# First stage and the head of the second attention worked in batch halves, with fillers and small steps moved

### What does this kernel compute?

```python
# layer 0: depthwise conv, LayerNorm, Gelu, then offsets and a softmaxed mask per point
x1 = depthwise3x3(xn, dw_w) + dw_b
mu = mean(x1, -1); var = mean((x1 - mu) ** 2, -1)
x1 = gelu((x1 - mu) * rsqrt(var + EPS) * ln_g + ln_b)
offset = x1 @ w_off + b_off
mask = softmax((x1 @ w_msk + b_msk).reshape(n, H, W, G, P), axis=-1)
...  # bilinear samples at the offset points, weighted by mask, then @ w_out + b_out
# end of the convolution block
xc = bn(concat([y @ cv3_w, x @ cv2p_w])); xc = where(xc >= 0, xc, 0.1 * xc)
t = hard_swish(bn(xc @ cv4_w))
# second attention (causal, linear), on LayerNorm(t)
q, k, v = split(ln(t) @ W.T + b); q = elu(q) + 1; k = elu(k) + 1
t = t + sum_{s<=t}(q_t . k_s) v_s / (sum_{s<=t} q_t . k_s + 1e-6)
# filter weights, used by the spectral layer
y_soft = softmax(log_weights + gumbel); weights = one_hot(argmax(y_soft)) - y_soft + y_soft
```

### What was edited?

The first stage is worked as two halves of 128x256: centring, square and deviations of both halves, then both Gelus. The order and the banks of the point matmuls change; the bias grid is made by GpSimd; the steps that make the filter weights move from the first stage into steps 10, 14, 20 and 22 of the loop. Thirty fillers stand ahead of the first transposes. The last two convolutions and the second attention's LayerNorm, queries and keys go by halves as well, with fewer fillers; the transposes of the residual come behind the values, an Exp of an unread tile is added between the two halves of the third attention's queries, and four fillers behind its values. The diff, cut:

```diff
+        CENTRE_BANK, VAR_BANK, RSTD_BANK = (3, 2), (4, 4), (5, 3)
+
+        MXY = [(ACC, 0, 1, 0, 2), (X_REP, 1, 2, 0, 1), (Y_REP[1], 1, 2, 1, 1), (Y_REP[0], 3, 1, 0, 2),
+               (S1, 0, 1, 2, 2), (S1 + 1, 1, 2, 2, 1), (S1 + 2, 1, 2, 3, 1), (S1 + 3, 3, 1, 2, 2)]
+        HALF_MXY = len(MXY) // B2
...
+        WEIGHTS_AT = (10, 14, 20, 22)
...
-            sp.dma_start(spec[:], spec_in).then_inc(spec_loaded, 16)
+            sp.dma_start(spec[:, 0:SPEC_HEAD], spec_in[:, 0:SPEC_HEAD]).then_inc(spec_loaded, 16)
...
+            pool.wait_ge(deform_loaded, 16)
+            nc.gpsimd.tensor_tensor(bias_g[:], d_("grid").rearrange("p (h r) -> p h r", h=TH),
+                                    d_("b_cat").unsqueeze(1).broadcast_to([P, TH, NP * QG]), ALU.add).then_inc(bias_ready, 1)
...
+            half_of = [slice(b2 * NB * BQ // B2, (b2 + 1) * NB * BQ // B2) for b2 in range(B2)]
+
+            def inverse_std(b2):
+                dve.wait_ge(std_ready, b2 + 1)
+                V.reciprocal(ln_std[:, half_of[b2]], ln_std[:, half_of[b2]]).then_inc(rstd_ready, 1)
+
+            def over_std(b2):
+                cols = slice(b2 * T, (b2 + 1) * T)
+                dve.wait_ge(centred, b2 + 1)
+                dve.wait_ge(rstd_ps, b2 + 1)
+                V.tensor_tensor(ln_sq[:, cols], x1[:, cols], PS[:, RSTD_BANK[b2], 0:T], ALU.mult).then_inc(normed, 1)
+
+            inverse_std(0)
+            over_std(0)
+            inverse_std(1)
+            over_std(1)
...
+            def filter_weights(part):
+
+                if part == 0:
+                    dve.wait_ge(w_exp, 1)
+                    step(V.tensor_reduce(w_sum[:], w_soft[:], AX.X, ALU.add))
+                    step(V.reciprocal(w_sum[:], w_sum[:]))
+                    step(V.tensor_scalar(w_soft[:], w_soft[:], w_sum[:], None, ALU.mult))
+                    step(V.tensor_reduce(w_max[:], w_soft[:], AX.X, ALU.max))
+                    step(V.tensor_scalar(w_hot[:], w_soft[:], w_max[:], None, ALU.is_equal))
+                if part == 1:
+                    step(V.tensor_tensor(w_hot[:], w_hot[:], z_("rank"), ALU.mult))
+                    step(V.tensor_reduce(w_max[:], w_hot[:], AX.X, ALU.max))
+                    step(V.tensor_scalar(w_hot[:], w_hot[:], w_max[:], None, ALU.is_equal))
+                    step(V.tensor_tensor(w_hot[:], w_hot[:], w_soft[:], ALU.subtract))
+                    step(V.tensor_tensor(w_hot[:], w_hot[:], w_soft[:], ALU.add))
+                if part == 2:
+                    step(V.tensor_tensor(w_own[:], z_("active")[:, 0:NI - 1], z_("active")[:, 1:NI], ALU.subtract))
+                    step(V.tensor_tensor(w_own[:], w_hot[:, 0:NI - 1], w_own[:], ALU.mult))
+                    step(V.tensor_tensor(w_hot[:, NI - 1:NI], w_hot[:, NI - 1:NI], z_("active")[:, NI - 1:NI], ALU.mult))
+                    step(V.tensor_reduce(w_coef[:], w_own[:], AX.X, ALU.add))
+                    step(V.tensor_tensor(w_coef[:], w_coef[:], w_hot[:, NI - 1:NI], ALU.add))
+                if part == 3:
+                    dve.wait_ge(sigma_ready, 2)
+                    step(V.tensor_scalar(w_coef[:], w_coef[:], w_sigma[:], None, ALU.mult))
+                    dve.wait_ge(phi_loaded, 16 * 20)
+                    V.tensor_scalar(phi[:], phi[:], w_coef[:], None, ALU.mult).then_inc(phi_ready, 1)
...
             normalise(0)
             split(0)
-            dve.wait_ge(mxy_ready, 2)
+            add_bias(2)
+            add_bias(3)
+            add_bias(4)
+            dve.wait_ge(mxy_ready, HALF_MXY + 1)
             best_logit(1)
-            add_bias(2)
+            add_bias(5)
+            tent(0, 0)
             normalise(1)
-            add_bias(3)
-            tent(0, 0)
-            add_bias(4)
-            add_bias(5)
             tent(0, 1)
             add_bias(6)
             add_bias(7)
...
-                if q == 4:
-                    dve.wait_ge(phi_loaded, 16 * 20)
-                    V.tensor_scalar(phi[:], phi[:], w_coef[:], None, ALU.mult).then_inc(phi_ready, 1)
+                if q in WEIGHTS_AT:
+                    filter_weights(WEIGHTS_AT.index(q))
...
+            for b2, cols in enumerate(image_half):
+                normed_half(5, b2, CAT_BANK[b2])
+                V.scalar_tensor_tensor(cat[:, cols], lin[:, cols], 0.1, lin[:, cols], ALU.mult, ALU.max).then_inc(conv_ready, 1)
+            dve.wait_ge(conv_ready, 7)
...
+            centre_and_square(0, first_half[0])
+            deviations(0, first_half[1])
+            centre_and_square(1, second_half[0])
+            deviations(1, second_half[1])
+            gelu(0, first_half[0])
+            gelu(1, second_half[0])
+            act.wait_ge(w_logit, 1)
+            A.activation(w_soft[:], w_soft[:], ACT.Exp).then_inc(w_exp, 1)
...
+            for b2, cols in enumerate(image_half):
+                act.wait_ge(centre2_ps, b2 + 1)
+                A.activation(ln2_c[:, cols], PS[:, CENTRE2_BANK[b2], 0:T], ACT.Square).then_inc(squared2, 1)
+                A.activation(ln2_b[:, cols], PS[:, CENTRE2_BANK[b2], 0:T], ACT.Copy).then_inc(centred2, 1)
+                act.wait_ge(var2_ps, b2 + 1)
+                A.activation(tok_v[:, b2 * half:(b2 + 1) * half], PS[:, VAR2_BANK[b2], 0:half], ACT.Sqrt,
+                             bias=eps[:, 2:3]).then_inc(std2_ready, 1)
+            A.activation(unread[:], bn_std[:], ACT.Exp)
+            act.wait_ge(mix_loaded, 16)
+            for b2, cols in enumerate(image_half):
+                act.wait_ge(q2_ps, b2 + 1)
+                A.activation(q_exp[:, cols], PS[:, Q2_BANK[b2], 0:T], ACT.Exp, bias=m_("bq2")).then_inc(exp2_ready, 1)
+                act.wait_ge(k2_ps, b2 + 1)
+                A.activation(k_exp[:, cols], PS[:, K2_BANK[b2], 0:T], ACT.Exp, bias=m_("bk2")).then_inc(exp2_ready, 1)
+                A.activation(k_lin[:, cols], PS[:, K2_BANK[b2], 0:T], ACT.Relu, bias=m_("bk2")).then_inc(k2_relu, 1)
...
+                if b2 == 0:
+                    A.activation(unread[:], bn_std[:], ACT.Exp)
...
+            depthwise(0, range(DW_V, NP))
+            depthwise_end(0)
+            pe.wait_ge(dw_bias_ready, 1)
+            depthwise(1, range(DW_V, DW_V + 2))
+            variances(0)
+            depthwise(1, range(DW_V + 2, NP))
+            spread_inverse(0)
+            depthwise_end(1)
+            variances(1)
+            spread_inverse(1)
+            keep_clock(8)
             pe.wait_ge(deform_loaded, 16)
-            w_cat = d_("w_cat")
-            for bank, bq, nq, n, nn in MXY:
-                for i in range(nn):
-                    last = M.matmul(PS[:, bank, i * NQ:(i + nq) * NQ], x1g[:, (n + i) * P:(n + i + 1) * P],
-                                    w_cat[:, bq * NQ:(bq + nq) * NQ], start=True, stop=True)
-                last.then_inc(mxy_ps, 1)
+            points(0)
+            points(1)
...
             pe.wait_ge(mxy_ready, 1)
+            keep_clock(30, ACC)
             first_rows()
...
-            M.matmul(PS[:, 2, :], c_("cv2p"), yA[:], start=True, stop=False)
+            for b2, (_, cols) in enumerate(halves):
+                M.matmul(PS[:, CAT_BANK[b2], 0:T], c_("cv2p"), yA[:, cols], start=True, stop=False)
             keep_clock(1)
             pe.wait_ge(conv_ready, 5)
+            for b2 in range(B2):
+                M.matmul(PS[:, CAT_BANK[b2], 0:T], c_("cv3")[:, b2 * P:(b2 + 1) * P], trunk[:], start=False,
+                         stop=True).then_inc(conv_ps, 1)
+            keep_clock(2)
             for b2, (_, cols) in enumerate(halves):
-                last = M.matmul(PS[:, 2, cols], c_("cv3")[:, b2 * P:(b2 + 1) * P], trunk[:], start=False, stop=(b2 == B2 - 1))
-            last.then_inc(conv_ps, 1)
-            keep_clock(5)
-            pe.wait_ge(conv_ready, 6)
-            conv(6, [(c_("cv4"), cat[:])], N)
-
-            keep_clock(7)
+                pe.wait_ge(conv_ready, 6 + b2)
+                M.matmul(PS[:, CV4_BANK[b2], 0:T], c_("cv4"), cat[:, cols], start=True, stop=True).then_inc(conv_ps, 1)
+            keep_clock(3)
...
+            centre2(0)
+            keep_clock(1)
+            var2(0)
+            centre2(1)
+            keep_clock(1)
+            rstd2(0)
+            var2(1)
+            keep_clock(2)
+            rstd2(1)
+            pe.wait_ge(mix_loaded, 16)
+            for b2, (_, cols) in enumerate(halves):
+                pe.wait_ge(normed2, b2 + 1)
+                M.matmul(PS[:, Q2_BANK[b2], 0:T], m_("q2"), ln2_b[:, cols], start=True, stop=True).then_inc(q2_ps, 1)
+                M.matmul(PS[:, K2_BANK[b2], 0:T], m_("k2"), ln2_b[:, cols], start=True, stop=True).then_inc(k2_ps, 1)
+            for n in range(NB):
+                last = M.matmul(PS[:, V2_BANK, n * P:(n + 1) * P], ln2_b[:, n * P:(n + 1) * P], m_("v2"), start=True, stop=True)
+            last.then_inc(v2_ps, 1)
             for n in range(NB):
                 last = M.transpose(PS[:, 5, n * P:(n + 1) * P], hid[:, n * P:(n + 1) * P], e_("ident"))
```

(153 more changed lines are left out.)

83 lines of the change are left out of this document (29 added, 54 removed).

### Where does the old version spend its time?

One profiled execution on the slowest core, in us unless ns is written; L12 is line 12 of the kernel. 1 busy time (PEld: TensorE's weight loads), 2 busy tenths in 40 slices (PEclk: granted clock), 3 DMA queues, 4 the chain that ended last, 5 costly groups with the idle time before them and its releaser, 6 DMA issues.

```text
span 299.3 us, 5666 instructions
## 1 busy us (share of the span) xinstructions
PE 274.5 (92%) x2111; PEld 175.8 (59%) x2111; DVE 210.0 (70%) x394; ACT 167.1 (56%) x334; POOL 118.4 (40%) x115
## 2 busy tenths in 40 slices
PE   8996799898989898999999988999999989799997
PEld 8684434333423243333333656779899988557896
DVE  3959879999988998999985334278483143647790
ACT  8462889888978897888852210653240131854301
POOL 5000559799977897898761000050600000000000
PEclk9999979999999999999999999999999998879999
DMA  6632334604044004400005449800000000000001
GB/s 227 164 44 34 63 52 142 158 3 79 2 81 81 0 2 79 81 1 0 2 2 159 174 148 154 95 2 2 2 0 2 0 2 1 0 0 3 0 2 35
DMA packets 42333, 15.56 MB, mean 52 GB/s; under 512 B 39289, under 2 KB 40578, under 8 KB 42050
## 3 DMA queue, kind: packets, MB, share of 16 engines
q1 hardware_dynamic: 42306, 15.20, 23.7%
HBM read 8.24 MB, written 2.49 MB: 36 GB/s over the span
## 4 chain that ended last, share of the span: by engine, by line
PE 56%; DVE 17%; POOL 11%; ACT 8%; issue 5%; DMA 1%; SPq 0%; DVEq 0%; ACTq 0%
PE PS L1629 9%; PE PS L1298 8%; PE PS L1392 7%; POOL prod L546 6%; DVE prod L771 5%; PE PS L1408 4%; PE PS L1456 3%; DVE mhat L762 3%; ACT hat_x L1119 3%; PE PS L1758 2%; ACT upper L1107 2%; PE PS L1661 2%; PE PS L1470 2%; PE PS L1679 1%; PE PS L1689 1%
## 5 line engine op out<-in xcount | busy, mean ns | idle before, releaser
L771 DVE TENSOR_TENSOR prod<-PS,hat_x 128x1024 f32<-128x1024 f32 x72 | 87.2, 1212 | 3.3 <-PE PS L1392 3.2
L546 POOL TENSOR_TENSOR prod<-prod 128x512 f32<-128x512 f32 x62 | 78.7, 1278 | 18.4 <-DVE prod L771 18.2
L1392 PE MATMUL PS<-mhat,img 64*128 64x512 f32 (+1 forms) x320 | 80.3, 584 | 4.4 <-DVE prod L771 3.9
L1113 ACT ACTIVATE abs_x<-PS 128x512 f32<-128x512 f32 x72 | 43.1, 598 | 17.6 <-PE PS L1379 15.0
L1298 PE MATMUL PS<-idle 128*128 128x128 f32 x280 | 39.8, 298 | 1.0 <-POOL idle L524 1.0
L1392 PEld LDWEIGHTS PS<-mhat,img 64*128 64x128 f32 x320 | 27.5, 189 | 22.0 <-issue 15.6
L1298 PEld LDWEIGHTS PS<-idle 128*128 128x128 f32 x280 | 37.3, 210 | 4.2 <-issue 3.1
L1119 ACT ACTIVATE hat_x<-abs_x 128x1024 f32<-128x1024 f32 x36 | 38.3, 1063 | 0.0
L762 DVE SCALAR_TENSOR_TENSOR mhat<-PS,upper 128x256 f32<-128x256 f32 x72 | 30.1, 418 | 7.0 <-ACT upper L1107 6.3
L1378 PEld LDWEIGHTS PS<-rows,above 48*128 48x128 bf16 x72 | 6.7, 93 | 38.6 <-issue 38.4
L1408 PE MATMUL PS<-prod,deform 128*32 128x256 f32 x328 | 25.5, 389 | 3.2 <-POOL prod L546 2.3
(11 more groups left out here) (307 smaller groups left out, 445.7 us busy)
## 6 DMA issues: line engine op xcount, KB each, us to landing
taps<-taps_dram SPq DMA_DIRECT2D x16, 120.0 KB, 4.1
cblock<-cblock_dram SPq DMA_DIRECT2D x1, 1585.5 KB, 6.6
mix<-mix_dram SPq DMA_DIRECT2D x1, 1462.0 KB, 7.1
taps_dram<-taps_half SPq DMA_DIRECT2D x4, 256.0 KB, 3.6
taps_dram<-taps_half SPq DMA_DIRECT2D x4, 224.0 KB, 2.5
deform<-deform_dram SPq DMA_DIRECT2D x1, 788.5 KB, 6.2
matrices<-m_plus_dram SPq DMA_DIRECT2D x4, 128.0 KB, 3.3
matrices<-m_minus_dram SPq DMA_DIRECT2D x4, 128.0 KB, 3.3
```

The costliest lines, as they stand in the source:

```text
L546: nc.gpsimd.tensor_tensor(prod[:, q % NPROD, k, :, 0], prod[:, q % NPROD, k, :, 0], prod[:, q % NPROD, k, :, 1], ALU.add).then_inc(both_re ...
L771: V.tensor_tensor(prod[:, q % NPROD, k].rearrange("p h s t -> p h (s t)"), PS[:, S1 + 2 * k:S1 + 2 * k + 2, :], hat_x[:, q % NBUF], ALU.mu ...
L1113: A.activation(abs_x[:, h], PS[:, X_REP, :], ACT.Abs).then_inc(abs_x_ready, 1)
L1392: last = M.matmul(PS[:, S1 + 2 * k + h, c0:c1], img[half, b, k, :], mhat[half, q % NBUF, c0:c1], start=True, stop=True)
```

### How long did it take before?

| | |
|---|---|
| median of 3 runs | 299.9 us (296.9 to 302.29) |
| profiled execution | 301.07 us, span 299.3 us |
| busy, TensorE / VectorE / ScalarE / GpSimd | 92% / 70% / 56% / 40% |
| chain that ended last | TensorE 56%, VectorE 17%, GpSimd 11%, ScalarE 8% |
| fillers (L1298) on that chain | 8% of the span |
| 72 products of the loop (L771), VectorE | 87.2 us busy |

### What was expected?

It took the serial start and the second attention's serial head to bound the kernel where the change acts. +3.0 + 2.0 - 3.2 = +1.8 us against 299.9, half put down to loop slack: 300.9 us, range 295.5 to 305.5.

### What happened to the run time?

Run time went up by 3.7%.

The changed kernel takes 310.06 us (median of 4 runs, 308.72 to 312.56) against 300.48 us (4 runs, 296.9 to 302.29): a ratio of 1.037, with a 95% interval of 1.025 to 1.049. It is slower. Its profiled execution took 310.04 us, with a span of 308.3 us against 299.3. Medians in this text are of all runs of a kernel and ratios of its fast runs alone (a run over 1.5% above its kernel's fastest does not count as fast); by fast runs alone the kernel before is at 299.8 to 299.9 us in place of 300.48 to 300.9, the changed kernel without its fillers at 303.5 in place of 305.79, and no other median moves by more than 0.4 us.

What follows compares the result with a forecast made beforehand.

Steps and rivals of the forecast that it cites:

- the filter weights' move into the loop: Sampling loop: some 14 steps of 0.16 us, about 0.05 between, 3 us on a busy VectorE; counted +2.0 us.
- slack: Sampling loop: half of the summed +1.8 us was put down to loop slack, giving 300.9 us.
- The fillers: Ahead of the first transposes: 30 fillers, 60 passes, 6.7 to 7.8 us; transposes later by 5.8 us.
- the start's delay: Start: transposes 5.8 us later; VectorE's bias adds and the clock give back 2.8 us, leaving +3.0.
- the clock: Behind the fillers: granted clock, 0.77 from 35 to 40 us, should stay up; part of the 2.8 us given back.
- The first point matmul: Serial start: expected near 20.2 us, against 20.54, the gain of the halves ending at TensorE behind eight fillers (16 passes).
- The head by halves: Second attention's head, 17.06 us: overlapping halves save 3.5 us, 0.3 lost at ScalarE's tap split, so -3.2.

### Why was the prediction wrong?

300.9 us was forecast, in a range of 295.5 to 305.5, and 310.06 us measured.

- **Main cause, and the step that failed.** The prediction priced the filter weights' move into the loop at 2.0 us: some 14 steps of 0.16 us with 0.05 between them, 3 us of VectorE time, partly taken by slack. It then halved its whole sum of +1.8 us for slack (which gives 300.8 us; it wrote 300.9). Put alone into the kernel before, the move costs 9.1 us or a little more (309.97 us against 299.8 to 300.9), as much as the whole change. The moved steps are 16, but their number is not what went wrong: seven of them do not take 0.16 to 0.23 us in the loop but 1.08, 0.48, 1.13, 0.45, 1.19, 1.19 and 0.48 us, and each of these ends when an operation of GpSimd ends. The prediction looked at VectorE's slack and left GpSimd out. With GpSimd's additions left out around the steps the kernel took 300.19 us and all steps but one 0.15 to 0.23; with the steps outside the loop, where GpSimd is idle, the changed kernel took 300.45 us.
- **How a few held steps make 9 us.** The stretches in which VectorE was kept from its products are 84.26 to 86.47, 100.79 to 102.81 and 123.00 to 126.64 us, 7.9 us together. A preparation of the batch norm, now beside an addition, took 1.11 us for 0.18. That is 8.8 us, and the loop grew by 9.13. That the two are close is no proof: part of the 8.8 was probably slack, and part of the growth is low clock (0.65 and 0.67 of 2.4 GHz from 125 to 135 us, where TensorE had been idle 3.13 us and its next eight matmul passes took 2.08 us for 1.14). How the 9 us divide between holding and clock was not measured. With the additions left out, the same steps held the products for 3.8 us in all and the loop did not grow (123.3 us against 123.27).
- **The shared ports.** The Trainium skill says in "SBUF — State Buffer", section "Who interferes with whom", that a VectorE instruction with two SBUF inputs contends with a GpSimd instruction that reads SBUF, and in its section "SBUF: two separate sides" that the one that starts first keeps the shared ports for the whole instruction while "the other fully blocks". The traces agree: 1.19 us for 0.16, ending with GpSimd's addition. The first of these sections also says that a reduce does not contend here. The traces agree: the reduces took 0.15 or 0.16 us with GpSimd busy. The loop's own products, which read one input from PSUM, took 1.21 us in either kernel.
- **The fillers.** The prediction gave 30 fillers 6.7 to 7.8 us and had 2.8 us of the start's delay come back. They took 6.86. Without them the changed kernel took 305.79 us (301.77 to 308.04), 4.3 us less, or 5.0 between the profiled spans; that some comes back was right, and the size fits, as far as four scattered runs tell. Once the filter weights' steps were out of the loop, the fillers cost only 1.1 us (300.45 us with them, 299.37 without). But the clock, which the prediction had stay up behind them, did not: it was 0.80 from 45 to 50 us, and from the first product to 80.30 us the loop won back only 0.3 us.
- **The first point matmul** was forecast at 20.2 us, a little earlier than the 20.54 before. It came at 22.41, and at 21.1 to 21.4 in three other kernels with the same stage: the second half's inverse deviations were spread only by 19.7 us, and then the eight fillers ran. In the changed kernel's own trace TensorE also waited 1.02 us for a DMA, and the clock was 0.66 from 20 to 25 us. From the transposes to the first product it then took 1.4 us more than before, for which the sum had nothing. So the start, forecast to cost 3.0 us, made the first product 9.65 us late. This is a second miss, but not the one that made the kernel slower: with the small steps out of the loop the kernel starts its loop 7.6 us late and is as fast as before, since the second attention's head and the third attention give that back.
- **The head by halves** was right in mechanism and a little small in size: 3.2 us less was forecast, and from the closing convolution to the first scores it was 4.3 less (12.73 us against 17.06).
- **Left out: the third attention.** The prediction took nothing for the early table load (the Exp of an unread tile) and the four fillers. Alone in the kernel before they bring 3.8 us (296.68 against 300.49 us); the first softmax Exp then follows the queries by 0.38 us, not 1.79, and the clock behind it is 1.00, not 0.68.
- So the spans differ by +9.65 at the start, +9.13 in the loop, -4.32 in the head and -5.46 behind it: +9.0. The sum had +3.0, +2.0, -3.2 and nothing, and the forecast took half of their total. It would have been further off still if the gain that it left out had not offset a part of what it priced too low.

### What carries over to other kernels?

Before small VectorE steps are moved into a loop, look at what GpSimd does there, not only at VectorE's slack: a step with its tensors in SBUF can be held for the rest of GpSimd's operation, here 1.19 us for 0.16, while here a reduce (0.16 us) and a product with a PSUM input (1.21 us) were not. A better place for such steps is one where GpSimd is idle and VectorE waits anyway: there the steps took 0.15 to 0.23 us and the loop kept its length (122.9 us). Idle GpSimd alone is not enough, for with the fillers gone VectorE had work at that place, and the same steps made the first product 2.9 us later. And since a gain elsewhere can hide a cost, each part of a combined change should be timed alone: here one part cost 9.1 us and another brought 3.8.

### What did the runs show of the hardware?

- A VectorE operation on 1 to 7 elements per partition, `tensor_tensor` or `tensor_scalar`, took up to 1.19 us when GpSimd was adding 128x512 fp32 tiles in SBUF (1.27 us each), and ended with the addition within 0.03 us. GpSimd's additions were not longer for it. A `reciprocal` (0.17 us) and the reduces (0.15 and 0.16 us) beside such an addition were not held.
- Two of these in a row met two additions in a row: the second began 0.03 us after the first ended (124.71 and 124.68 us) and was held again, to the end of the second addition.
- The granted clock dropped in or behind several stretches of 5 us in which TensorE had been short of work: 0.65 in one with 1.99 us of work, 0.51 in one with 2.06, 0.77 behind one with 3.06. It did not drop behind every such stretch: it stayed 1.00 with 3.37 us of work (100 to 105 us), and with 2.71 us from 35 to 40 us in the kernel that leaves additions out. The 30 fillers ahead of the opening (60 passes, 1.00 all the while) did not keep the clock up 10 us later (0.80).
